# Early loads of x into buffers of spent weights, and an earlier turn of one tile, in a fused cross-attention and feed-forward kernel

## The chip, the cores and the metric

One core of one Trainium2 chip runs the whole program. The metric is the device time of one execution in microseconds (us), from a few runs of the same kernel; the profile shown here is of one further execution. The core's engines are named as the profile names them: PE (TensorE, with PEld for its weight loads), DVE (VectorE), ACT (ScalarE), POOL (GpSimd) and SP (SyncE, which here only issues DMAs).

## The reference, cut to what matters

```python
def xattn(query, key_value, key_mask, Wq, bq, Wk, bk, Wv, bv, Wo, bo):
    Q, K, V = query @ Wq + bq, key_value @ Wk + bk, key_value @ Wv + bv
    scores = einsum('bqh,bkh->bqk', Q, K) / sqrt(512)
    scores = where(key_mask[:, None, :], scores, -1e9)
    return einsum('bqk,bkh->bqh', softmax(scores), V) @ Wo + bo

def ffn(x, theta, phi, theta_noise, phi_noise):
    real = x @ cos(theta + theta_noise)
    imag = x @ sin(phi + phi_noise)
    return sqrt(real * real + imag * imag)

x = x + xattn(layernorm(x), ctx, mask, Wq, ..., bo)    # x: 2 x 2048 x 512, ctx: 2 x 77 x 512
x = x + ffn(layernorm(x), theta, phi, theta_noise, phi_noise)
```

## The kernel before

The 4096 rows of x are cut into 8 groups of 512 rows (group m is batch m % 2, block m // 2), and a group into 4 tiles of 128 rows. A prologue folds the weights: Wq and the keys become a 512 x 77 matrix a_keys for each batch, V and Wo become vw, and the cosines and sines become pairs of half-precision matrices w_hi and w_lo. In the prologue Wq lies in the buffer wqT, Wo in wo, theta and phi in angle_w[0] and angle_w[1], and the rounded turns of the angles in turns. None of these five is needed once the matrices made from it stand.

After that, each group m goes through two halves. In the attention half x is scaled and split into two half-precision parts on ACT (high_x, L916) and DVE (low_x, L1230), turned by a DMA transpose into xnT (transpose_x, L322), multiplied by a_keys on PE (score_product, L660), made into probabilities, split again (low_probs, L1182), turned into pT (transpose_probs, L316) and multiplied by vw (attend, L573 and L575); DVE adds the old x (residual, L1192) and gets x2. In the second half x2 is normalised on DVE, POOL and ACT, split into h_split (ACT L906 and L910, then low_half, L1223), turned into hT by a DMA transpose (transpose_h, L309), multiplied by the two matrix pairs on PE (feed, L597 to L599; feed_and_score, L673 to L677, which mixes score products of another group in), squared on ACT, added on DVE, rooted and stored.

The order is written out by hand for each engine. PE's step n does the second half of group n: tiles 0 and 1, then, mixed in, attend of group n + 1 (its four tiles between the products) and the scores of group n + 2. Step 1 is first_step (L701), steps 2 to 6 are step (L716), and group 7 closes. ACT, DVE and POOL have a step of their own for each n, which prepares the normalised tiles of group n + 1, the probabilities of group n + 2 and the split x of groups n + 2 and n + 3.

SP issues every DMA transpose, every store and most loads, one after the other; each transpose waits at the head of SP's list for its input (lo_made, p_lo_made or xn_lo_made), and whatever stands behind it waits too. In step 1 the order is: pT of group 2, tile 0 of x of group 3, tile 2 of h of group 1, tiles 1 to 3 of x of group 3, tile 3 of h of group 1, the store of group 0. From step 2 on it is: pT of group n + 1, tiles 2 and 3 of h of group n, tiles 2 and 3 of x of group n + 2, the store of group n - 1, then tiles 0 and 1 of h of group n + 1 and of x of group n + 3 in turn.

The x of a group is one load of 1 MB. Before the steps SP issues group 2 (L364, after x2_made has 4), group 3 (L370, after sine_made has 4) and group 4 (L375, after x2_made has 8). Groups 5, 6 and 7 are issued by ACT in its steps 1, 2 and 3 (L1040 to L1042), after the probabilities, when all four tiles of x2 of group n + 2 are made, since they go into buffers that these residuals read: group 5 into xb[0], group 6 into x_more (which is angle_w[1]), group 7 into xb[1].

Of the kernel before, what the change touches and what calls it, by code (L numbers as in the profile page):

```python
# [34 lines left out]
F32 = mybir.dt.float32  # L35
# [10 lines left out]
CH = DIM // P  # L46
TILES = 4
# [24 lines left out]
def build(nc, x, xT, ctxT, mask, Wk, WqT, Wv, Wo, bq, bk, bv, bo, theta, theta_noise, phi, phi_noise, out):  # L72
    with ExitStack() as ctx:
# [104 lines left out]

        x_more = angle_w[1][:, :].rearrange("p (j d) -> p j d", j=TILES)
        x2_more = angle_n[1][:, :].rearrange("p (j d) -> p j d", j=TILES)  # L180
        x_of = [xb[0], xb[1], xb[0], x_more, xb[1], xb[0], x_more, xb[1]]
        x2_of = [(x2[0], x2[1], x2_more)[m % 3] for m in range(GROUPS)]
        xn_split = angle_n[0][:, :].bitcast(F16).rearrange("p (j s d) -> p j s d", j=TILES, s=2)
        xnT = angle_w[0][:, :].bitcast(F16).rearrange("p (j s c r) -> p j s c r", j=TILES, s=2, c=CH)
# [75 lines left out]
        @block.sync  # L260
        def _(sp):
            def load_x(m):
                sp.dma_start(x_of[m][:, :, :], x[m % 2, m // 2]).then_inc(x_loaded[m], 16)

            def load_xT(batch, blk):
                sp.dma_start(xTb[:, :, :], xT[batch, blk]).then_inc(xT_loaded, 16)

            def load_theta(c):
                cols_ = slice(DIM * c, DIM * c + DIM)
                sp.dma_start(angle_w[0][:, cols_], theta[:, cols_]).then_inc(ld_theta[c], 16)  # L270
                sp.dma_start(angle_n[0][:, cols_], theta_noise[:, cols_]).then_inc(ld_theta[c], 16)

            def load_phi(half):
                cols_ = slice(HALF * half, HALF * half + HALF)
                sp.dma_start(angle_w[1][:, cols_], phi[:, cols_]).then_inc(ld_phi[half], 16)

            def load_second_x(j):
                sp.dma_start(xb[1][:, j, :], x[1, 0, :, j, :]).then_inc(ld_second_x[j], 16)

            sp.dma_start(ctx_t[:, :, :], ctxT).then_inc(ld_ctx, 16)  # L280
            for half in range(2):
                chunks = slice(CH // 2 * half, CH // 2 * half + CH // 2)
                sp.dma_start(wk[:, chunks, :], Wk[:, chunks, :]).then_inc(ld_wk[half], 16)
            for k in range(CH):
                sp.dma_start(wqT[:, k, :], WqT[:, k, :]).then_inc(ld_wq[k], 16)
            load_xT(0, 0)
            load_x(0)
            sp.dma_start(wv[:, :, :], Wv).then_inc(ld_wv, 16)
            sp.dma_start(wo[:, :, :], Wo).then_inc(ld_wo, 16)
            load_second_x(0)  # L290
            load_second_x(1)
            load_theta(0)
            load_theta(1)
            load_second_x(2)
            load_second_x(3)
            load_theta(2)
            load_theta(3)
            load_phi(0)
            sp.wait_ge(scores_mm, 1)
            load_xT(1, 0)  # L300
            load_phi(1)

            def transpose_h(m, tiles):


                for j in tiles:
                    sp.wait_ge(lo_made, TILES * m + j + 1)
                    sp.sem_inc(transposes_sent, 1)
                    sp.dma_start_transpose(hT[j][:, :, :, :].rearrange("p s c r -> p (s c) r"),  # L309
                                           h_split[j][:, :, :].rearrange("p s d -> p (s d)")).then_inc(hT_ready[j], 16)  # L310

            def transpose_probs(m):

                sp.wait_ge(p_lo_made, m)
                sp.sem_inc(transposes_sent, 1)
                sp.dma_start_transpose(pT[:, :, :], p_split[:, :, :].rearrange("p t s -> p (t s)")).then_inc(pT_ready, 16)  # L316

            def transpose_x(m, tiles):

                for j in tiles:  # L320
                    sp.wait_ge(xn_lo_made, TILES * (m - 3) + j + 1)
                    sp.dma_start_transpose(xnT[:, j, :, :, :].rearrange("p s c r -> p (s c) r"),  # L322
                                           xn_split[:, j, :, :].rearrange("p s d -> p (s d)")).then_inc(xnT_ready[j], 16)

            def step(n):

                if n < LAST:
                    if n > 1:
                        sp.wait_ge(att_mm, TILES * (n + 1))
                    transpose_probs(n + 1)  # L330
                if n == 1:
                    sp.wait_ge(scores_mm, 3)
                    transpose_x(3, [0])
                transpose_h(n, [2])
                if n > 1:
                    transpose_h(n, [3])
                if n == 1:
                    transpose_x(3, [1, 2, 3])
                elif n + 2 < GROUPS:
                    transpose_x(n + 2, [2, 3])  # L340
                if n == 1:
                    transpose_h(n, [3])
                sp.wait_ge(result_made, n)
                sp.dma_start(out[(n - 1) % 2, (n - 1) // 2], result[:, :, :]).then_inc(stored, 16)
                if n < LAST:
                    transpose_h(n + 1, [0])
                if n + 3 < GROUPS:
                    sp.wait_ge(scores_mm, n + 3)
                    transpose_x(n + 3, [0])
                if n < LAST:  # L350
                    transpose_h(n + 1, [1])
                if n + 3 < GROUPS:
                    transpose_x(n + 3, [1])

            transpose_h(0, [0])
            transpose_h(0, [1])
            transpose_h(0, [2])
            sp.wait_ge(scores_mm, 2)
            load_xT(0, 1)
            sp.wait_ge(vw_hi_ready, 1)  # L360
            sp.dma_start(vw_stack[1][REST - KEYS:REST, :, :],
                         vw_stack[0][0:KEYS, :, :]).then_inc(vw_stacked, 16)
            sp.wait_ge(x2_made, TILES)
            load_x(2)  # L364
            sp.wait_ge(vw_lo_ready, 1)
            sp.dma_start(vw_stack[0][KEYS:P, :, :], vw_lo[0:P - KEYS, :, :]).then_inc(vw_stacked, 16)
            sp.dma_start(vw_stack[1][0:REST - KEYS, :, :], vw_lo[P - KEYS:KEYS, :, :]).then_inc(vw_stacked, 16)
            transpose_probs(1)
            sp.wait_ge(sine_made, 4)
            load_x(3)  # L370
            transpose_h(0, [3])
            transpose_h(1, [0])
            transpose_h(1, [1])
            sp.wait_ge(x2_made, TILES * 2)
            load_x(4)  # L375
            for n in range(1, GROUPS):
                step(n)
            for j in range(TILES - 1):
                sp.wait_ge(result_made, LAST + j + 1)
                sp.dma_start(out[1, BLOCKS - 1, :, j, :], result[:, j, :]).then_inc(stored, 16)  # L380
            for half in range(2):
                cols_ = slice(HALF_DIM * half, HALF_DIM * half + HALF_DIM)
                sp.wait_ge(result_made, LAST + TILES + half)
                sp.dma_start(out[1, BLOCKS - 1, :, TILES - 1, cols_], result[:, TILES - 1, cols_]).then_inc(stored, 16)
            sp.wait_ge(stored, 16 * (LAST + TILES + 1))
# [432 lines left out]
        def _(act):  # L818
# [188 lines left out]
            def step(n):  # L1007

                q, r = n + 2, n + 3
                square(n - 1, 3, 1)  # L1010
                if n == 1:
                    high_x(3, 0)
                    high_x(3, 1)
                if n > 1:
                    high_half(n, 3)
                if q < GROUPS:
                    high_x(q, 2)
                    high_x(q, 3)
                square(n, 0, 0)
                square(n, 0, 1)  # L1020
                if n == 1:
                    high_half(1, 3)
                roots(n - 1)
                square(n, 1, 0)
                square(n, 1, 1)
                if r < GROUPS and n > 1:
                    high_x(r, 0)
                    high_x(r, 1)
                high_half(n + 1, 0)
                square(n, 2, 0)  # L1030
                if r < GROUPS and n == 1:
                    high_x(r, 0)
                high_half(n + 1, 1)
                square(n, 2, 1)
                if r < GROUPS and n == 1:
                    high_x(r, 1)
                if q < GROUPS:
                    exps(q)
                    high_probs(q)
                if n + 4 < GROUPS:  # L1040
                    act.wait_ge(x2_made, TILES * (n + 2))
                    act.dma_start(x_of[n + 4][:, :, :], x[n % 2, (n + 4) // 2]).then_inc(x_loaded[n + 4], 16)  # L1042
                square(n, 3, 0)
                high_half(n + 1, 2)
# [471 lines left out]
```

## Time and profile before

| | |
|---|---|
| runs | 245.49 us median of 3 (245.43 to 247.49) |
| profiled execution, its own time | 245.06 us |
| its span, first to last instruction | 243.3 us |
| PE busy | 230.7 us, 95% of the span |
| DVE busy | 182.9 us, 75% |
| ACT busy | 158.4 us, 65% |
| POOL busy | 83.8 us, 34% |
| granted TensorE clock | 1.00 over the whole span |
| moved by DMA | 44.82 MB |

Times in a trace count from the first instruction of the span. A matmul of 512 columns shows as 0.38 us, but the next one starts 0.22 us after it: matmuls overlap in the array, and the time that PE takes for a run of them is read from start to start. A DMA has three times: the issue on the queue that sends it (a row of SP or ACT), its length (how long the queue is held), and the landing, counted from the issue.

### The profile page before, as it was taken

Reading aid. Unit: us, or ns where it says so; the run is one execution under the profiler, and the core shown is the slowest. Engines: PE = TensorE matmul, PEld = TensorE weight load, DVE = VectorE, ACT = ScalarE, POOL = GpSimd, SP = SyncE. Lnnn points to the kernel's source line nnn. Section 1 sums busy time; section 2 is a strip of 40 time slices with the busy share of each in tenths; the row PEclk is TensorE's granted clock in tenths of the full one; section 3 lists DMA queues with packets and bytes.
Section 4 is the critical chain, followed back from the end, with each engine's and each line's share of the span. In section 5 each row is a group of like instructions: output and inputs, shape, how many; then the busy total and the mean of one; then the engine's idle time right before and its main releaser. Section 6 shows DMA issues by size and latency. Waiting matters only on the chain.

```text
span 243.3 us, 4118 instructions
## 1 busy us (share of the span) xinstructions
PE 230.7 (95%) x1342; PEld 123.3 (51%) x1342; DVE 182.9 (75%) x363; ACT 158.4 (65%) x275; POOL 83.8 (34%) x188
## 2 busy tenths in 40 slices
PE   6899899999999799986999999999999999999993
PEld 2899438347544354443445544444455444444472
DVE  1676899988899888698967997799738771946543
ACT  2232788972657858795599369946991699065633
POOL 1002176810529274325432643074305130614000
PEclk9999999999999999999999999999999999999999
DMA  7999989999156964997579566976782444233542
GB/s 188 376 420 385 383 281 167 131 354 261 30 143 166 190 210 84 232 206 216 89 210 207 146 172 172 215 193 155 129 164 74 151 87 89 109 106 63 168 161 87
DMA packets 69935, 44.82 MB, mean 184 GB/s; under 512 B 63670, under 2 KB 63926, under 8 KB 67485
## 3 DMA queue, kind: packets, MB, share of 16 engines
q1 hardware_dynamic: 68533, 40.22, 63.3%
q10 hardware_dynamic: 1096, 3.33, 4.4%
q0 software_dynamic: 288, 1.05, 2.6%
q8 instruction: 8, 0.13, 0.2%
q14 instruction: 10, 0.08, 0.1%
HBM read 20.42 MB, written 8.39 MB: 118 GB/s over the span
## 4 chain that ended last, share of the span: by engine, by line
PE 33%; DVE 20%; DMA 17%; SPq 12%; POOL 7%; issue 6%; ACT 5%; POOLq 0%; DVEq 0%; ACTq 0%
DMA angle_n<-in_theta_noise 7%; DMA xb<-in_x 4%; SPq L316 4%; DMA angle_w<-angle_n 3%; PE re L597 3%; PE re L598 3%; PE re L599 3%; SPq L309 3%; DVE stats L1198 3%; DVE x L1192 3%; PE im L597 2%; PE im L598 2%; PE im L599 2%; PE score_bank L660 2%; DVE h_split L1223 2%
## 5 line engine op out<-in xcount | busy, mean ns | idle before, releaser
L449 POOL TENSOR_TENSOR veps<-mv,eps 128x1 f32<-128x1 f32 x28 | 18.0, 641 | 72.4 <-DVE mv L1205 72.4
L906 ACT ACTIVATE h<-x,shift,rstd 128x512 f32<-128x512 f32 x20 | 16.2, 810 | 37.7 <-POOL shift L456 37.7
L660 PE MATMUL score_bank<-a_split,angle_w 128*128 128x77 f16 x240 | 37.8, 199 | 2.5 <-DMA angle_w<-angle_n 2.5
L597 PE MATMUL re<-w_hi,hT 128*128 128x512 f16 x96 | 36.4, 379 | 0.1
L599 PE MATMUL re<-w_hi,hT 128*128 128x512 f16 x96 | 36.4, 379 | 0.0
L598 PE MATMUL re<-w_lo,hT 128*128 128x512 f16 x96 | 36.4, 379 | 0.0
L1223 DVE SCALAR_TENSOR_TENSOR h_split<-h,h_split 128x512 f16<-128x512 f32 x32 | 21.8, 683 | 14.4 <-ACT h_split L910 13.6
L597 PE MATMUL im<-w_hi,hT 128*128 128x512 f16 x84 | 31.8, 379 | 0.0
L599 PE MATMUL im<-w_hi,hT 128*128 128x512 f16 x84 | 31.8, 379 | 0.0
L598 PE MATMUL im<-w_lo,hT 128*128 128x512 f16 x84 | 31.8, 379 | 0.0
L660 PEld LDWEIGHTS score_bank<-a_split,angle_w 128*128 128x128 f16 x240 | 22.2, 98 | 11.8 <-DMA angle_w<-angle_n 3.1
L1244 DVE TENSOR_TENSOR wk<-sq_re,sq_im 128x512 f32<-128x512 f32 x27 | 18.6, 689 | 4.7 <-ACT sq_im L932 3.3
L910 ACT ACTIVATE h_split<-h 128x512 f16<-128x512 f32 x28 | 17.6, 630 | 0.9
L453 POOL TENSOR_TENSOR rstd<-veps,minus_half 128x1 f32<-128x1 f32 x28 | 18.0, 643 | 0.0
L1198 DVE BATCH_NORM_STATS2 stats<-x 128x6 f32<-128x512 f32 x24 | 16.6, 690 | 0.5
L1192 DVE SCALAR_TENSOR_TENSOR x<-att,inv_total,xb 128x512 f32<-128x512 f32 x16 | 11.9, 741 | 6.3 <-PE att L575 6.2
L932 ACT ACTIVATE sq_im<-im 128x512 f32<-128x512 f32 x28 | 16.3, 583 | 0.2 <-PE im L677 0.2
L932 ACT ACTIVATE sq_re<-re 128x512 f32<-128x512 f32 x27 | 15.6, 578 | 0.8 <-DVE angle_n L1192 0.8
L597 PEld LDWEIGHTS re<-w_hi,hT 128*128 128x128 f16 x96 | 9.4, 98 | 12.6 <-DMA hT<-h_split 1.7
L599 PEld LDWEIGHTS re<-w_hi,hT 128*128 128x128 f16 x96 | 9.4, 98 | 11.3
L598 PEld LDWEIGHTS re<-w_lo,hT 128*128 128x128 f16 x96 | 9.4, 98 | 11.0 <-issue 0.2
L677 PE MATMUL im<-w_hi,hT 128*128 128x512 f16 x36 | 13.7, 380 | 0.0
(213 smaller groups left out, 526.5 us busy)
## 6 DMA issues: line engine op xcount, KB each, us to landing
out_rows<-wv SPq DMA_DIRECT2D x7, 1024.0 KB, 3.9
xTb<-in_xT SPq DMA_DIRECT2D x3, 1024.0 KB, 9.2
xb<-in_x SPq DMA_DIRECT2D x3, 1024.0 KB, 8.6
xb<-in_x ACTq DMA_DIRECT2D x2, 1024.0 KB, 6.1
wk<-in_Wk SPq DMA_DIRECT2D x2, 512.0 KB, 6.0
wqT<-in_WqT SPq DMA_DIRECT2D x4, 256.0 KB, 7.3
wv<-in_Wv SPq DMA_DIRECT2D x1, 1024.0 KB, 12.8
wo<-in_Wo SPq DMA_DIRECT2D x1, 1024.0 KB, 16.0
```

The costliest lines, as they stand in the source:

```text
L449: nc.gpsimd.tensor_tensor(veps2[:, j:j + 1], mv2[:, j, 1:2], eps[:, 0:1], ALU.add).then_inc(eps2_added, 1)
L453: nc.gpsimd.tensor_tensor(rstd2[:, j:j + 1], veps2[:, j:j + 1], minus_half[:, 0:1], ALU.pow).then_inc(rstd2_made, 1)
L597: nc.tensor.matmul(bank_[:, :], hT[j][:, 0, k, :], w_hi[part][:, k, :], start=(k == 0), stop=False)
L598: nc.tensor.matmul(bank_[:, :], hT[j][:, 0, k, :], w_lo[part][:, k, :], start=False, stop=False)
L599: last = nc.tensor.matmul(bank_[:, :], hT[j][:, 1, k, :], w_hi[part][:, k, :], start=False, stop=(k == CH - 1))
L660: last = nc.tensor.matmul(score_bank[:, KEYS * tile:KEYS * tile + KEYS], xnT[:, tile, term // 2, k, :], a_split[term % 2][:, k, KEYS * bat ...
L910: nc.scalar.activation(h_split[j][:, 0, :], h[j % 2][:, :], ACT.Copy, scale=H_SCALE).then_inc(hi_made, 1)
L932: nc.scalar.activation((sq_re, sq_im)[part][j % 2][:, :], (re_bank, im_bank)[part][j % 2][:, :], ACT.Square, scale=UNSCALE).then_inc((re_s ...
L1192: nc.vector.scalar_tensor_tensor(out=x2_of[m][:, j, :], in0=att_bank[j % 2][:, :], scalar=inv_total[:, j:j + 1], in1=x_of[m][:, j, :], op0 ...
L1198: nc.vector.bn_stats(stats2[:, j, :], x2_of[m][:, j, :]).then_inc(stats2_made, 1)
L1223: nc.vector.scalar_tensor_tensor(out=h_split[j][:, 1, :], in0=h[j % 2][:, :], scalar=H_SCALE, in1=h_split[j][:, 0, :], op0=ALU.mult, op1=A ...
L1244: nc.vector.tensor_tensor(power[:, j, :], sq_re[j % 2][:, :], sq_im[j % 2][:, :], ALU.add).then_inc(power_made, 1)
```

## The change

The x of groups 2, 3, 4 and 5 goes into wqT, wo, turns and x_more (angle_w[1], where phi was); groups 6 and 7 go into xb[0] and xb[1]. SP issues groups 2 to 5, each after a wait that tells that its new buffer is spent: a_mm for Wq, vw_mm for Wo, angle_ready for the turns, sine_made for phi. The load of group 4 moves ahead of tile 0 of h of group 1, and that of group 5 from ACT to SP, behind tile 1 of h of group 1. ACT keeps groups 6 and 7 at their places in steps 2 and 3, and waits there for x2_made of 4 and 8. The DMA transpose of tile 2 of h of group 1 leaves step 1 of SP and stands ahead of it, behind a wait for att_mm of 8 (the last attend of group 1, which PE does after its last reading of tile 2 of group 0).

```diff
-        x_of = [xb[0], xb[1], xb[0], x_more, xb[1], xb[0], x_more, xb[1]]
+        x_of = [xb[0], xb[1], wqT, wo, turns[:, :].bitcast(F32).rearrange("p (j d) -> p j d", j=TILES), x_more, xb[0], xb[1]]
...
                 if n == 1:
                     sp.wait_ge(scores_mm, 3)
                     transpose_x(3, [0])
-                transpose_h(n, [2])
+                else:
+                    transpose_h(n, [2])
...
-            sp.wait_ge(x2_made, TILES)
+            sp.wait_ge(a_mm, CH)
             load_x(2)
...
             transpose_probs(1)
-            sp.wait_ge(sine_made, 4)
+            sp.wait_ge(vw_mm, 2)
             load_x(3)
             transpose_h(0, [3])
+            sp.wait_ge(angle_ready, 4)
+            load_x(4)
             transpose_h(1, [0])
             transpose_h(1, [1])
-            sp.wait_ge(x2_made, TILES * 2)
-            load_x(4)
+            sp.wait_ge(sine_made, 4)
+            load_x(5)
+            sp.wait_ge(att_mm, TILES * 2)
+            transpose_h(1, [2])
...
-                if n + 4 < GROUPS:
-                    act.wait_ge(x2_made, TILES * (n + 2))
+                if n > 1 and n + 4 < GROUPS:
+                    act.wait_ge(x2_made, TILES * (n - 1))
                     act.dma_start(x_of[n + 4][:, :, :], x[n % 2, (n + 4) // 2]).then_inc(x_loaded[n + 4], 16)
```

## Rows read from the trace of the kernel before

**Rows 1.** Timeline of PE, rows with idle time: start, us, what [idle <- releaser]

```profile
81.56 0.39 PE L673 MATMUL re<-w_hi,hT 128*128 128x512 f16 x1 [1.33 <-DMA hT<-h_split]
...
111.36 0.21 PE L660 MATMUL score_bank<-a_split,angle_w 128*128 128x77 f16 x1 [1.96 <-DMA angle_w<-angle_n]
...
160.37 0.21 PE L660 MATMUL score_bank<-a_split,angle_w 128*128 128x77 f16 x1 [0.50 <-DMA angle_w<-angle_n]
```

**Rows 2.** Timeline of PE, single matmuls

```profile
61.22 0.38 PE L597 MATMUL im<-w_hi,hT 128*128 128x512 f16 x1
...
69.28 0.38 PE L597 MATMUL re<-w_hi,hT 128*128 128x512 f16 x1
...
94.96 0.38 PE L597 MATMUL re<-w_hi,hT 128*128 128x512 f16 x1
...
122.37 0.38 PE L597 MATMUL re<-w_hi,hT 128*128 128x512 f16 x1
...
135.54 0.20 PE L660 MATMUL score_bank<-a_split,angle_w 128*128 128x77 f16 x1
...
146.55 0.38 PE L597 MATMUL re<-w_hi,hT 128*128 128x512 f16 x1
```

**Rows 3.** Timeline of SP, DMA issues: start, us that SP is held, what

```profile
70.22 0.33 SPq L263 DMA_DIRECT2D xb<-in_x  x1
...
90.41 1.23 SPq L309 DMA_TRANSPOSE hT<-h_split  x1
...
99.84 4.10 SPq L316 DMA_TRANSPOSE pT<-p_split  x1
...
131.64 2.72 SPq L322 DMA_TRANSPOSE angle_w<-angle_n  x2
```

**Rows 4.** The line that turns pT: issue times in ns, min/median/max

```profile
L316 SPq DMA_TRANSPOSE pT<-p_split x7: 1232/1272/4497, 53.0 to 198.3; - x7
```

**Rows 5.** DMA issues by line: KB each, median us to landing

```profile
xb<-in_x ACTq DMA_DIRECT2D x2, 1024.0 KB, 6.1
...
angle_w<-angle_n SPq DMA_TRANSPOSE x20, 3.3
```

**Rows 6.** Timeline of DVE

```profile
70.70 0.68 DVE L1223 SCALAR_TENSOR_TENSOR h_split<-h,h_split 128x512 f16<-128x512 f32 x1
...
92.13 0.91 DVE L1151 SCALAR_TENSOR_TENSOR logits<-score_bank,factor,c_keys 128x77 f32<-128x77 f32 x4 [1.72 <-PE score_bank L660]
...
103.02 0.69 DVE L1223 SCALAR_TENSOR_TENSOR h_split<-h,h_split 128x512 f16<-128x512 f32 x1 [1.05 <-ACT h_split L910]
...
113.37 0.75 DVE L1192 SCALAR_TENSOR_TENSOR x<-att,inv_total,angle_w 128x512 f32<-128x512 f32 x1 [0.93 <-PE att L575]
...
133.94 0.75 DVE L1192 SCALAR_TENSOR_TENSOR x<-att,inv_total,xb 128x512 f32<-128x512 f32 x1 [1.76 <-PE att L575]
```

**Rows 7.** Timeline of ACT, rows with idle time

```profile
98.69 0.60 ACT L932 ACTIVATE sq_re<-re 128x512 f32<-128x512 f32 x1 [0.83 <-DVE angle_n L1192]
...
101.51 0.81 ACT L906 ACTIVATE h<-angle_n,shift,rstd 128x512 f32<-128x512 f32 x1 [0.38 <-POOL shift L456]
```

**Rows 8.** The transpose of tile 3 of h of group 0: issue, and landing

```profile
L309 SPq DMA_TRANSPOSE hT<-h_split x1: 1231/1231/1231, 55.3 to 55.3; - x1
...
DMA to landing us min/median/max: 5.7/5.7/5.7
```

**Rows 9.** The transpose of tile 2 of h of group 0: issue, and landing

```profile
L309 SPq DMA_TRANSPOSE hT<-h_split x1: 1233/1233/1233, 44.7 to 44.7; - x1
...
DMA to landing us min/median/max: 3.1/3.1/3.1
```

**Rows 10.** The chain that ended last, three pieces: start, us, what

```profile
46.02 0.57 SPq L266
...
47.68 8.60 DMA xb<-in_x
...
106.75 4.57 DMA angle_w<-angle_n
```

## The prediction

> **What bounds the kernel now.** I read the busy shares first (PE 95% of the span), then the timeline of PE for its idle rows, then the timeline of SP and of DVE for what PE waited for. Behind the prologue PE hardly pauses: three rows show it idle for longer than 0.4 us for a DMA transpose [rows 1]. What these pauses cost is read from the lengths of PE's steps. A step starts with the first product of tile 0: step 1 at 69.28, step 2 at 94.96, step 3 at 122.37, step 4 at 146.55 [rows 2]. So step 1 lasts 25.68 us, step 2 27.41, step 3 24.18. All three hold the same matmuls, and step 3 has no idle row, so 24.18 is the step without a pause. Step 1 loses 1.50 us (before 81.56, to tile 2 of h of group 1), step 2 loses 3.23 (1.96 of it before 111.36, to tile 2 of x of group 4; the rest just ahead of it, to pT and to tile 2 of h), and step 4 loses 0.50 at 160.37 [rows 1]. Together 5.2 us. More than that the change can't win in the steps: the rest is PE at work.
>
> **Why the three pauses are there.** In step 1 tile 2 of h is ready on DVE at 70.70 + 0.68 = 71.38 [rows 6], but SP has the load of group 4 at 70.22 [rows 3], then pT and a tile of x ahead of it, so the turned tile reaches PE only at 81.5. In step 2 the transpose of pT holds SP for 4.10 us at 99.84 [rows 3], where the median of the seven is 1.27 [rows 4]. What differs is a load: ACT sends x of group 5 as soon as the last residual ends, just before ACT's next work at 98.69 [rows 7], and such a load lands after 6.1 us [rows 5], about when SP is let go (99.84 + 4.10 = 103.94). All that stands behind pT on SP moves by 2.8 us, and the last of it lands at 106.75 + 4.57 = 111.32 [rows 10], where PE stands idle.
>
> **The change part by part.** *Loads of groups 2 and 3.* Their waits become weaker, their places on SP stay. Group 2 goes out at 47.68 [rows 10], behind the copy of vw that needs vw_hi_ready; the wait taken away was already over. I cost both at 0, as nothing moves.
>
> *Load of group 4* goes from 70.22 to behind the transpose of tile 3 of group 0, so to about 55.3 + 1.2 = 56.5 [rows 8]. SP has nothing else to send until h of group 1 is made, so SP's time is free. What it could hurt is the transpose just ahead of it: that tile lands at 55.3 + 5.7 = 61.0 [rows 8] and PE uses it at 61.22 [rows 2], with 0.2 us to spare. Bounds: 0, as the transpose at 44.7 landed after 3.1 us [rows 9] with a load right behind it at 46.02 [rows 10]; and 4.0, if the tile lands only with the new load and that takes the 8.60 us of the load at 47.68 [rows 10] (56.5 + 8.6 = 65.1 against 61.0). I take 0, since the row at 44.7 is the same pair of neighbours.
> The Trainium skill (DMA: Bandwidth & Descriptors, section "Two DMAs through the same engine are not ordered") speaks against this: descriptors of one queue start in order but are pipelined, and a later one may be finished while an earlier one has not yet written. By that rule the tile could be held by the load behind it, which is the mechanism of the slower rival below; the pair at 44.7 doesn't bear it out (3.1 us), and the sum would be 4.0 us higher where it did.
>
> *Load of group 5* leaves ACT's step 1 and is sent by SP behind tile 1 of h of group 1, at 70.2 at the latest, where the load of group 4 stood [rows 3]. Tile 2 of h then goes out at 71.4 into the tail of this load. Bounds for its landing: 74.5 (3.1 us, rows 9) and 78.8 (if it lands only with the load, and that takes 8.6 us as at 47.68, rows 10). PE wants it at 81.56 - 1.50 = 80.06, so either is in time: step 1 gets its 1.50 us back. The new wait for att_mm is over by then, as PE does that attend before 69.28. pT of group 2 and tile 0 of x of group 3 stand behind it on SP as before, and tiles 1 to 3 of x move up by one transpose, 1.3 us (half of the 2.72 for two, rows 3). ACT is rid of its wait for the last residual: 0.83 us of idle time [rows 7].
>
> *What is late next, step 2.* PE would start it at 94.96 - 1.50 = 93.46. Its first tile was sent at 90.41 [rows 3] by a DVE that didn't wait for PE, and lands some 3.1 us later, at 93.5: just in time, no spare time left. DVE waits 1.72 us for the scores at 92.13 [rows 6], so from there on DVE can follow PE's 1.50. ACT can't do so fully, but with 0.83 and the 0.38 at 101.51 [rows 7] gone, it brings tile 3 of h to DVE 1.21 us sooner: 103.02 becomes 101.81 [rows 6]. That tile is ready at 102.50, holds SP for 1.3 us to 103.80, and tile 2 of x follows and lands after 3.3 us [rows 5], at 107.10. PE wants it 13.17 us into its step (135.54 - 122.37, rows 2): at 106.63. So 0.47 us of the pause stays, and step 2 gives back 3.23 - 0.47 = 2.76.
>
> *Step 3.* It had no pause because the one in step 2 had given the others time. Now PE starts it at 93.46 + 24.18 + 0.47 = 118.11, 4.26 sooner, but DVE comes only 1.21 + 0.93 = 2.14 sooner (0.93 was its wait for PE at 113.37, rows 6). ACT still sends a load here, that of group 6, and pT is held behind it as in step 2 of before. Tile 2 of x was sent at 131.64 [rows 3], landing at 134.94; 2.14 sooner is 132.80. PE wants it at 118.11 + 13.17 = 131.28. A new pause of 1.52 us.
>
> *Step 4.* It starts at 118.11 + 24.18 + 1.52 = 143.81. DVE's work for it hangs on the first residual at 133.94, behind 1.76 us of waiting for PE [rows 6], so it can come up to 3.9 us sooner (2.14 + 1.76); the tile that ended the idle time at 160.37 then lands at 156.5, and PE wants it at 143.81 + 13.17 = 156.98. The 0.50 goes. Behind step 4 no load is sent, and I count nothing.
>
> **Sum.** 1.50 + 2.76 - 1.52 + 0.50 = 3.24 us off the profiled execution: 245.06 becomes 241.8 (245.06 is the span of 243.3 and 1.8 around it). The median of the runs stands 0.43 above the profiled execution, so I predict 242.2 for the median.
>
> **The rivals.**
> *All 5.2 us go* (240.3). For it: pT is held for 4.1 us only while an ACT load lands, and if the load of group 6 leaves the steps alone, step 3 has no new pause. Against: that load stands where it stood, and DVE was the late one in steps 1 and 2.
> *Only the tile moved out of step 1 counts* (243.2 to 244.5, say 244.0): PE gets its 1.50 back, but in step 2 DVE and ACT don't follow, because the work that makes tiles 2 and 3 is what is late, and the load was only beside it. For it: the idle time of DVE at 103.02 ends with ACT, not with a DMA [rows 6]. Against: the 4.10 us at 99.84.
> *Slower, by the load of group 4*: it lands on the tail of the transpose at 55.3, tile 3 of group 0 comes up to 4.0 us late, PE stands idle at 61.22, and all that feeds DVE (two attends and the scores of group 2) comes behind that. At the full price 242.2 + 4.0 = 246.2. It decides from a delay of 3.5 us on (0.2 to spare and the 3.24 won). For it: 0.2 us to spare. Against: the pair at 44.7.
> *The change doesn't do what it says*: true for two of the four loads, which stay where they are; the forecast holds this already.
>
> **How the numbers follow.** Forecast (241.2 to 243.2) 0.58; all of it (240.3) 0.15; only the moved tile (244.0) 0.20; slower by the load (246.2) 0.07. A measurement of this kernel tells about 1% from no change, 2.45 us, so faster by over 1% means under 243.04. That is nearly all of the forecast (0.54) and all of the full gain: 0.69. Slower by over 1%, over 247.9, needs more than the full price of the last rival: 0.03. The rest, 0.28, is within 1%. The range goes from the full gain to the case of the moved tile alone: 240.2 to 244.4. It leaves out the slower rival and the ends of the others.
>
> **What would show it.** Right: no idle row of PE before the third tile of step 1; pT of group 3 held for about 1.3 us instead of 4.10; step 2 within 0.3 of 24.7; a pause of 1 to 2 us in step 3, before the scores that read tile 2 of x, with pT of group 4 held for about 4 us; step 4 at 24.2. Wrong: step 3 as long as step 4 without a pause (then the gain is near 5), an idle row of PE at 61 (the load of group 4), or step 2 still at 26 us or more with pT held for 1.3 us (then DVE and ACT were the bound, and the load wasn't).

## The result, and the profile after

The changed kernel takes 243.34 us in the median of 7 runs (242.31 to 243.89), the kernel before 245.49 in 7 runs beside it: a ratio of 0.989 with a 95% interval of 0.985 to 0.993. The forecast was 242.2. The profiled execution took 243.09 us with a span of 241.3, against 245.06 and 243.3: 1.97 us less, where the steps of the forecast added up to 3.24. Of the kernel with the moved tile alone, steps and landings are read from a second profile, since the TensorE clock fell during the first.

The lines of the changed kernel stand five lower in the code of PE, DVE, ACT and POOL: L602 is what L597 was, L665 what L660 was. Here are the rows of PE with idle time, as in [rows 1]: start, us, what, and in brackets the idle time and what ended it.

```profile
62.45 0.39 PE L602 MATMUL im<-w_hi,hT 128*128 128x512 f16 x1 [1.07 <-DMA hT<-h_split]
...
109.30 0.21 PE L665 MATMUL score_bank<-a_split,angle_w 128*128 128x77 f16 x1 [1.11 <-DMA angle_w<-angle_n]
...
134.20 0.21 PE L665 MATMUL score_bank<-a_split,angle_w 128*128 128x77 f16 x1 [0.37 <-DMA angle_w<-angle_n]
```

The idle time at 81.56 is gone, and so is that at 160.37. The one at 111.36 is down from 1.96 to 1.11. A new one stands at 62.45, in front of the products that [rows 2] show at 61.22 without any. The one at 134.20 is the pause that was forecast for step 3, smaller. Now the first products of steps 1 to 5 (timeline of PE, as in [rows 2]):

```profile
70.52 0.38 PE L602 MATMUL re<-w_hi,hT 128*128 128x512 f16 x1
...
94.69 0.38 PE L602 MATMUL re<-w_hi,hT 128*128 128x512 f16 x1
...
120.32 0.38 PE L602 MATMUL re<-w_hi,hT 128*128 128x512 f16 x1
...
145.22 0.38 PE L602 MATMUL re<-w_hi,hT 128*128 128x512 f16 x1
...
169.38 0.38 PE L602 MATMUL re<-w_hi,hT 128*128 128x512 f16 x1
```

The differences are the lengths of the steps, and they say where the time went. Step 4 of before ended at 171.38.

| | before | after | forecast change | measured change |
|---|---|---|---|---|
| start of step 1 | 69.28 | 70.52 | 0 | +1.24 |
| step 1 | 25.68 | 24.17 | -1.50 | -1.51 |
| step 2 | 27.41 | 25.63 | -2.76 | -1.78 |
| step 3 | 24.18 | 24.90 | +1.52 | +0.72 |
| step 4 | 24.83 | 24.16 | -0.50 | -0.67 |
| sum | | | -3.24 | -2.00 |

The four steps together gave back 3.24 us (1.51 + 1.78 - 0.72 + 0.67), to the hundredth what was forecast, but that is luck: step 2 gave back 0.98 less, the new pause of step 3 cost 0.80 less, and step 4 gave back 0.17 more. What is left of the miss is the 1.24 ahead of step 1. The timeline of SP has the causes (start, us that SP is held, what; as in [rows 3]):

```profile
55.86 1.23 SPq L309 DMA_TRANSPOSE hT<-h_split  x1
57.13 0.60 SPq L263 DMA_DIRECT2D turns<-in_x  x1
...
72.23 1.23 SPq L309 DMA_TRANSPOSE hT<-h_split  x1
...
99.58 1.23 SPq L316 DMA_TRANSPOSE pT<-p_split  x1
...
104.92 3.04 SPq L322 DMA_TRANSPOSE angle_w<-angle_n  x2
...
123.33 4.00 SPq L316 DMA_TRANSPOSE pT<-p_split  x1
```

The load of group 4 stands at 57.13, behind tile 3 of h of group 0. Tile 2 of h of group 1 goes out at 72.23. The pT of group 3 holds SP for 1.23 us, as forecast, where it was 4.10 [rows 3]; the pT of group 4, which still has a load by ACT in front of it, holds it for 4.00. Two landings, each from the view of one line in a short window; first tile 3 of h of group 0, sent at 55.86 (as in [rows 8]):

```profile
L309 SPq DMA_TRANSPOSE hT<-h_split x1: 1232/1232/1232, 55.9 to 55.9; - x1
...
DMA to landing us min/median/max: 6.5/6.5/6.5
```

It lands at 62.40 instead of 61.01, and PE starts on it at 62.45. The spare time of 0.2 us was all there was. Next is tile 2 of x of group 4, sent at 104.92, for which PE waits at 109.30:

```profile
L322 SPq DMA_TRANSPOSE angle_w<-angle_n x1: 1319/1319/1319, 104.9 to 104.9; - x1
...
DMA to landing us min/median/max: 4.3/4.3/4.3
```

It takes 4.3 us to land, where the forecast had taken 3.3. What DVE and ACT did ahead of it (timelines, as in [rows 6, 7]), first DVE:

```profile
102.85 0.69 DVE L1228 SCALAR_TENSOR_TENSOR h_split<-h,h_split 128x512 f16<-128x512 f32 x1 [1.05 <-ACT h_split L915]
```

And ACT:

```profile
98.53 0.58 ACT L937 ACTIVATE sq_re<-re 128x512 f32<-128x512 f32 x1
...
101.34 0.81 ACT L911 ACTIVATE h<-angle_n,shift,rstd 128x512 f32<-128x512 f32 x1 [0.38 <-POOL shift L461]
```

ACT's 0.83 us of waiting ahead of 98.69 [rows 7] is gone with its load, but its 0.38 us behind POOL stayed, and DVE makes the low half of tile 3 at 102.85, only 0.17 us sooner than before.

### The profile page after: what moved, and what is told of

It is laid out like the page before. It is cut to its first block, busy times and chain, and to the rows that moved or that the text cites. A ratio compares the mean times of both kernels' runs of the same rounds, so it can differ in the third digit from the quotient of the medians.

```text
span 241.3 us, 4118 instructions
## 1 busy us (share of the span) xinstructions
PE 231.3 (96%) x1342; PEld 123.2 (51%) x1342; DVE 183.3 (76%) x363; ACT 158.0 (65%) x275; POOL 85.1 (35%) x188
## 4 chain that ended last, share of the span: by engine, by line
PE 41%; DMA 16%; DVE 15%; ACT 10%; SPq 8%; issue 4%; POOL 4%; POOLq 0%; DVEq 0%; ACTq 0%
DMA angle_n<-in_theta_noise 7%; PE im L602 4%; PE re L602 4%; PE im L604 4%; PE re L604 4%; PE re L603 4%; PE im L603 4%; DMA angle_w<-in_phi_noise 3%; DMA hT<-h_split 3%; PE score_bank L665 3%; SPq L316 2%; PE im L678 2%; PE im L682 2%; PE im L680 2%; DVE stats L1203 2%
## 5 line engine op out<-in xcount | busy, mean ns | idle before, releaser
L665 PE MATMUL score_bank<-a_split,angle_w 128*128 128x77 f16 x240 | 37.8, 199 | 1.5 <-DMA angle_w<-angle_n 1.5
L602 PE MATMUL re<-w_hi,hT 128*128 128x512 f16 x96 | 36.4, 379 | 0.0
L602 PE MATMUL im<-w_hi,hT 128*128 128x512 f16 x84 | 31.8, 379 | 1.1 <-DMA hT<-h_split 1.1
L604 PE MATMUL im<-w_hi,hT 128*128 128x512 f16 x84 | 31.8, 379 | 0.0
L665 PEld LDWEIGHTS score_bank<-a_split,angle_w 128*128 128x128 f16 x240 | 22.3, 98 | 10.9 <-DMA angle_w<-angle_n 2.1
L602 PEld LDWEIGHTS re<-w_hi,hT 128*128 128x128 f16 x96 | 9.4, 98 | 12.2 <-DMA hT<-h_split 1.1
L602 PEld LDWEIGHTS im<-w_hi,hT 128*128 128x128 f16 x84 | 8.2, 98 | 11.2 <-DMA hT<-h_split 1.6
```

What stands on the lines that cost most here:

```text
L602: nc.tensor.matmul(bank_[:, :], hT[j][:, 0, k, :], w_hi[part][:, k, :], start=(k == 0), stop=False)
L604: last = nc.tensor.matmul(bank_[:, :], hT[j][:, 1, k, :], w_hi[part][:, k, :], start=False, stop=(k == CH - 1))
L665: last = nc.tensor.matmul(score_bank[:, KEYS * tile:KEYS * tile + KEYS], xnT[:, tile, term // 2, k, :], a_split[term % 2][:, k, KEYS * bat ...
```

## The experiments

Each kernel was compared with the kernel before on the same chip. The kernel before had medians of 245.5 to 247.3 us in these comparisons, so across them the ratios are compared rather than the microseconds. A pause below is read from start to start, so it can be a little over the idle time that a row shows.

**The moved tile alone.** The kernel before, with tile 2 of h of group 1 sent ahead of step 1, and every load where it was.

```diff
             load_x(4)
+            sp.wait_ge(att_mm, TILES * 2)
+            transpose_h(1, [2])
...
-                transpose_h(n, [2])
+                else:
+                    transpose_h(n, [2])
```

> The kernel before with the turn of tile 2 of h of group 1 moved ahead of step 1 on SP, and every load of x where it was (group 5 still by ACT). Theory (two causes: the place of the tile makes the pause in step 1, the load on ACT's queue makes that in step 2, and behind it DVE, ACT and the transposes set the pace): step 1 is 24.2 us long, pT of group 3 is still held for about 4 us, but DVE follows PE by about 1.4 us, so step 2 is 27 to 28 us long and 1.0 to 1.5 us stay: 244.0 to 244.5. Rival (the moved tile is the whole of the change): as fast as the changed kernel, 243.3.

Measured: 246.47 us in the median of 12 runs, ratio 1.001 (0.997 to 1.005). No gain that a run can tell. I took that for a gain given back in step 2, and the same kernel ran again for a second profile.

> The kernel before with only tile 2 of h of group 1 moved, unaltered from its first run, for a second profile. Theory (the tile's gain is taken back in step 2, because the transposes behind the load by ACT come when they came before): step 1 at 24.2 to 24.4 us, step 2 at 28.3 to 29.0 us, its last transpose of x of group 4 issued at 106.4 to 107.0 us as in the kernel before (106.75). Rival (the first run's long step 2 was only its execution): step 2 at 27.4 us or less, as in the kernel before, and 1 us or more left.

Its profiled execution took 244.59 us, and the theory fell. Steps 1 to 4 start at 69.67, 93.84, 121.34 and 145.52: step 1 lasts 24.17, step 2 27.50 and step 3 24.18. So step 1 has its 1.50 us back and step 2 is as long as before, within 0.1. The transposes followed PE (timeline of SP):

```profile
98.73 4.02 SPq L316 DMA_TRANSPOSE pT<-p_split  x1
102.86 2.63 SPq L309 DMA_TRANSPOSE hT<-h_split  x2
105.55 2.70 SPq L322 DMA_TRANSPOSE angle_w<-angle_n  x2
```

pT is held for 4.02 us again, yet tile 2 of x of group 4 goes out at 105.55, where it was 106.75 [rows 10]: 1.2 us sooner. By this profile the tile alone is worth some 1.4 us in steps 1 to 3, with a start of step 1 that is 0.39 later; by the runs between a loss of 1.1 and a gain of 0.7.

The first profile shows what lies between the two. PE waits four times in its step 2, for 3.8 us together, the last time for 2.04, and 1.2 us later the granted clock falls to 0.50 (1.2 GHz); it stays there from 112.8 to 116.2 and is 1.00 (2.4 GHz) before and behind (the row of the last wait, then stretches of that profile: us, busy time of PE, PEld, DVE, ACT and POOL, granted clock, DMA share, GB/s):

```profile
111.53 0.21 PE L663 MATMUL score_bank<-a_split,angle_w 128*128 128x77 f16 x1 [2.04 <-DMA angle_w<-angle_n]
...
104.00:112.70 8.70, 4.91 (x38) 2.24 (x37) 7.25 (x13) 5.56 (x7) 4.46 (x7) 1.00 1.07 178
112.80:116.10 3.30, 3.30 (x15) 1.49 (x14) 2.01 (x4) 1.93 (x3) 0.33 (x2) 0.50 0.68 278
116.20:130.00 13.80, 13.35 (x71) 6.05 (x69) 10.85 (x24) 10.58 (x22) 5.58 (x16) 1.00 0.71 141
```

Over the whole execution one such stretch lowers the mean clock by 0.007, and 0.993 is just what many runs show: 8 of these 12 had a mean below 0.995, against 8 of the 29 of the kernel before. The other four took 244.29 to 245.13, median 244.55, against 245.38 for the other 21. So at an equal clock the tile alone is worth about 0.8 us, and the 1.001 is mostly a matter of the clock. Whether the waits of step 2 bring the clock down isn't shown: the profile of the kernel before has waits of 0.65 and 1.96 there and keeps its clock. But of the 99 runs with a clock on record of the kernels in which a load by ACT holds pT in step 2 (the kernel before, this one, and group 5 by ACT), 43 had a mean below 0.995, and of the 79 of the others 9.

**The loads alone.** The changed kernel with tile 2 of h of group 1 back in step 1.

```diff
-            sp.wait_ge(att_mm, TILES * 2)
-            transpose_h(1, [2])
...
-                else:
-                    transpose_h(n, [2])
+                transpose_h(n, [2])
```

> The changed kernel with tile 2 of h of group 1 back at its old place in step 1; the loads are those of the change. Theory: step 1 keeps a pause of 1.5 us before its third tile, pT of group 3 is held for 1.3 us and not 4.1, step 2 is 24.5 to 25.5 us long instead of 27.4, step 3 has a pause of 0.5 to 1.4: 243.2 to 244.0, so most of the gain without the moved tile. Rival (the moved tile is the whole of the change): 245.5, as before.

Measured: 244.40 us (12 runs), ratio 0.994 (0.991 to 0.997). The idle rows of PE up to 90 us:

```profile
62.25 0.39 PE L599 MATMUL im<-w_hi,hT 128*128 128x512 f16 x1 [1.02 <-DMA hT<-h_split]
...
82.14 0.39 PE L675 MATMUL re<-w_hi,hT 128*128 128x512 f16 x1 [0.85 <-DMA hT<-h_split]
```

The tile's pause is back at 82.14 and step 1 lasts 25.20. Step 2 lasts 26.16, longer than expected. The changed kernel is 1.06 us below this one in the median. The pause at 62 us is here too, so it doesn't come from the tile.

**The load of group 4 later.** The changed kernel, with that load behind tile 0 of h of group 1 and nothing right behind tile 3 of h of group 0.

```diff
             transpose_h(0, [3])
+            transpose_h(1, [0])
             sp.wait_ge(angle_ready, 4)
             load_x(4)
-            transpose_h(1, [0])
```

> The changed kernel with the load of group 4 sent one transpose later, behind tile 0 of h of group 1 (at about 66 us instead of 57), so that it no longer stands right behind tile 3 of group 0. Theory: that tile lands at about 61.0 and PE's idle time at 62 us goes, but the pace from there is set by DVE and the transposes, which were only 0.8 us late: 242.4 to 243.0. Rival (PE's 1.2 us there come through to the end in full): 242.1. Second rival (the load ahead of the tile was slow by chance, the load behind it has no part): the idle time stays and so does 243.3.

Measured: 243.04 us (6 runs), ratio 0.989 (0.985 to 0.993), the changed kernel's own. The load goes out at 66.00, and PE still waits for tile 3:

```profile
62.18 0.39 PE L602 MATMUL im<-w_hi,hT 128*128 128x512 f16 x1 [0.76 <-DMA hT<-h_split]
```

So the pause doesn't need the load behind the tile. The landings show more: the tile lands 1.0 to 1.1 us after the load of group 3 that is sent just ahead of it, in each of 13 profiles (before: 59.99 and 61.01; after: 61.30 and 62.40; here 61.12 and 62.14). From its issue, the tile takes 5.7 to 6.9 us in the eight profiles with the load of group 4 right behind it (middle 6.2), 5.7 to 6.3 in the five without it (middle 5.9). The load ahead of it goes out between 54.3 and 55.5, from execution to execution.

**Group 5 by ACT again.** The changed kernel, but ACT sends group 5 in step 1, at the place of before, into the new buffer and without a wait.

```diff
-            sp.wait_ge(sine_made, 4)
-            load_x(5)
...
-                if n > 1 and n + 4 < GROUPS:
-                    act.wait_ge(x2_made, TILES * (n - 1))
+                if n + 4 < GROUPS:
+                    if n > 1:
+                        act.wait_ge(x2_made, TILES * (n - 1))
                     act.dma_start(...)
```

> The changed kernel with the load of group 5 sent by ACT in its step 1 again, at its old place, but into the free buffer and without the wait for the last residual. Theory: pT of group 3 is held for about 4 us again, step 2 is 27 to 28 us long, and the time goes back to 244.2 to 245.0. Rival (the load on ACT's queue is beside the point, only the wait of ACT or the moved tile counted): 243.3.

Measured: 245.12 us (12 runs), ratio 0.998 (0.995 to 1.001). The load on ACT's queue, and then the pT of group 3 on SP's:

```profile
97.74 0.36 ACTq L1046 DMA_DIRECT2D angle_w<-in_x  x1
```

```profile
99.39 3.94 SPq L316 DMA_TRANSPOSE pT<-p_split  x1
```

ACT waits for nothing here, and pT is held for 3.94 us all the same; step 2 lasts 27.48. So it is the load in flight that holds pT, not ACT's wait ahead of it. Between this kernel and the changed one lie 1.78 us in the medians, most of the 2.15 that the change is worth.

**Quiet loads.** The changed kernel with no load by ACT at all: SP sends groups 6 and 7 in steps 1 and 2, behind the last transposes of each, where nothing on its list is due for some microseconds.

```diff
+                if n in (1, 2):
+                    sp.wait_ge(x2_made, TILES * n)
+                    load_x(n + 5)
                 sp.wait_ge(result_made, n)
...
-                if n > 1 and n + 4 < GROUPS:
-                    act.wait_ge(x2_made, TILES * (n - 1))
-                    act.dma_start(x_of[n + 4][:, :, :], x[n % 2, (n + 4) // 2]).then_inc(x_loaded[n + 4], 16)
```

> The changed kernel with no load of x on ACT's queue: SP sends group 6 behind tile 3 of h of group 1 (at about 84 us) and group 7 in its step 2 behind tile 3 of x of group 4 (at about 108 us), where SP has nothing to turn for some us. Theory (a load on ACT's queue just ahead holds pT for 4 us and makes what pauses there are in steps 3 and 4): pT of groups 4 and 5 is held for 1.3 us, step 3 is 24.2 us long instead of 24.9, and 0.5 to 0.9 us are won on the changed kernel: ratio to before 0.985 to 0.988. Rival (the chain of DVE and ACT sets the pace there, whatever the loads do): as the changed kernel, 0.989.

Measured: 241.36 us (240.82 to 242.99, 6 runs), ratio 0.978 (0.973 to 0.983), better than either case had it. Step 3 has no pause (24.17 us). The same kernel again:

> The changed kernel with groups 6 and 7 sent by SP at quiet places, unaltered from its first run (ratio 0.978, 0.973 to 0.983). If that run shows what the quiet loads are worth, the ratio is 0.974 to 0.983 again. If it was lucky in its executions, as the same kernel with the load of group 4 later (0.986) would have it, the ratio is 0.983 to 0.988. In both cases step 3 has no pause (24.2 us) and pT of groups 3, 4 and 5 hold SP for 1.3 us.

Measured: 241.94 us (241.35 to 244.99, 6 runs), ratio 0.984 (0.978 to 0.990). That is just inside the second case, so the first run was a little lucky, though the two intervals overlap. The two medians are the lowest of the study, below both given kernels: 1.6 to 2.2% off the kernel before. Part of this is the clock again: 15 of the 27 runs of the kernel before in these two comparisons had a mean below 0.995, and 1 of the 12 here. Among the others the medians are 241.36 against 245.55, and 241.70 against 244.91 (three runs only): 1.3 to 1.7%.

The pause at 62 us was 1.88 us in the first profile and 0.25 in the second, in one and the same kernel. Step 1 starts 1.94 us sooner in the second, but step 2 only 0.93, as PE then waits for the first tile of step 2. SP sends that tile behind the load of group 6 and the store of group 0, and it lands after 3.56 us, where it took 3.05 in the changed kernel:

```profile
94.53 0.39 PE L605 MATMUL re<-w_hi,hT 128*128 128x512 f16 x1 [0.52 <-DMA hT<-h_split]
```

So the place of the load of group 6 is not quite free either. The view of the line that turns pT, in the second run (as in [rows 4]):

```profile
L316 SPq DMA_TRANSPOSE pT<-p_split x7: 1231/1262/1277, 53.3 to 195.4; - x7
```

The longest of the seven is 1.28 us; it was 4.50 [rows 4]. With no load on ACT's queue, pT is never held.

**Quiet loads and the load of group 4 later; quiet loads with the tile in step 1 again.** Two combinations, run side by side. The first joins two edits above; the second takes the moved tile back out of the quiet kernel.

> The changed kernel with two edits together: the load of group 4 behind tile 0 of h of group 1, and groups 6 and 7 sent by SP where nothing of its list is due (no load by ACT). If the place of the load of group 4 costs nothing, as its own run said, this is the kernel with quiet loads again: ratio 0.976 to 0.983, pause at 62 us of 0.5 to 1.5 us. If it costs, and only ACT's loads had hidden that, the ratio is 0.970 to 0.975 and the pause at 62 us is under 0.3 us. In both cases pT of groups 4 and 5 hold SP for 1.3 us.

Measured: 242.59 us (6 runs), ratio 0.986 (0.981 to 0.990), pause at 62 us 0.77. The ratio is above both cases, so the later place is no gain here either.

> The changed kernel with quiet loads of groups 6 and 7, but tile 2 of h of group 1 turned in step 1 again, as in the kernel before. Theory: the tile's pause in step 1 (1.0 us with the early loads) comes back, and nothing behind it is late any more that could take the gain away, so the tile is worth what it shows: 1.0 us, ratio 0.981 to 0.986. Rival: the tile's gain is given back in step 2 (which PE then starts earlier, while the transposes come no sooner), as with ACT's loads in place: ratio 0.976 to 0.980, and step 2 shorter than 25.0 us against 25.5 with the tile moved.

Measured: 244.16 us (12 runs), ratio 0.992 (0.988 to 0.996). Slower than the theory said, and far from the rival's time. The tile's pause is back:

```profile
82.53 0.39 PE L678 MATMUL re<-w_hi,hT 128*128 128x512 f16 x1 [1.31 <-DMA hT<-h_split]
```

Steps 1 and 2 together last 51.74 us against 49.84 in the kernel beside it, 1.9 us; the medians differ by 1.57, though the place of the load of group 4 differs too. Of the 1.9, 1.47 is the tile's pause and 0.65 a longer wait for the first tile of step 2; step 2 gives back 0.23 (24.93 against 25.16). That first tile comes behind the load of group 6 and the store, as above, but here a read of instructions (told below) also starts at 91.81, in its flight, and it takes 5.52 us to land; what each of them costs isn't settled. So step 2 is as short as the rival had it, but the moved tile keeps most of its gain.

**The read that meets the transposes.** The remaining pause in step 2 waits for a transpose that takes 4.3 us instead of 3.3. The DMA view of the changed kernel from 106 to 109.4 us (mean share of the 16 DMA engines in tenths, and GB/s, in 40 slices; then the queues):

```profile
DMA  7459999999999000010000100099999999999999
GB/s 160 82 100 172 220 419 217 193 172 136 69 21 12 0 0 0 9 9 9 9 9 9 12 9 9 9 226 289 289 292 289 254 289 289 289 289 289 295 289 289
...
q1 hardware_dynamic: 1993, 0.50, 122.0%
q8 instruction: 1, 0.02, 1.6%
```

From slice 13 to slice 26, 1.1 us, the DMA engines are nearly empty (0 to 12 GB/s) although the transposes sent at 104.92 and after are not done. In the window lies one packet of the queue "instruction", 16 KB: it starts at 106.47 and occupies one DMA engine for 0.88 us. By this reading the others have nothing to do until that engine has caught up. The test moves this read: nine idle-time matmuls of 512 columns, whose results nothing reads, become 36 of 128 columns, so that PE's list of instructions is read at other times.

```diff
-                for _ in range(n):
-                    nc.tensor.matmul(re_bank[1][:, :], warm[:, 0:P], warm[:, :], start=True, stop=True)
+                for _ in range(4 * n):
+                    nc.tensor.matmul(re_bank[1][:, 0:P], warm[:, 0:P], warm[:, 0:P], start=True, stop=True)
```

> The changed kernel with PE's nine filler matmuls of 512 columns each replaced by four of 128, so that PE runs 27 more instructions of the kind in the same time; every later 16 KB read of the instruction queue then comes about 27 matmuls (some 4 us) earlier against the work. In the changed kernel such a read of 0.9 us on one DMA engine starts at 106.5, and the two transposes in flight land after 4.9 and 4.3 us. Theory (that read holds them): it starts at about 102, tile 2 of x of group 4 lands after about 3.3 us, step 2 is 24.6 to 25.0 us long instead of 25.6, and of the 0.6 to 1.0 us some may come back as a pause in step 3: ratio 0.985 to 0.988. Rival (two transposes sent close together take that long): they land after 4.3 us or more wherever the read is, and the time is that of the changed kernel, 0.989.

Measured: 244.77 us (12 runs), ratio 0.993 (0.989 to 0.998). The read now comes at 102.63, ahead of the transposes. The same view over their flight, from 105.2 to 108.6 us, has no gap and no packet of that queue:

```profile
DMA  9899999999998986899999999999995689999999
GB/s 202 148 214 208 226 202 202 199 223 214 208 175 157 220 151 133 187 214 211 223 196 235 199 217 205 220 196 169 175 193 112 142 187 220 226 211 202 235 181 223
...
q1 hardware_dynamic: 2671, 0.67, 102.3%
```

Tile 2 of x of group 4 lands after 3.3 us, and step 2 lasts 24.60 instead of 25.63. But the next reads moved as well. One starts at 126.94 in step 3, among the transposes that follow the load of group 6, and PE waits there three times (idle rows of PE):

```profile
131.12 0.39 PE L578 MATMUL att<-vw_stack,pT 128*128 128x512 f16 x1 [0.26 <-DMA pT<-p_split]
...
131.91 0.39 PE L678 MATMUL re<-w_hi,hT 128*128 128x512 f16 x1 [0.18 <-DMA hT<-h_split]
...
134.77 0.21 PE L665 MATMUL score_bank<-a_split,angle_w 128*128 128x77 f16 x1 [0.90 <-DMA angle_w<-angle_n]
```

Step 3 lasts 26.20. A later read starts at 214.35, while the transpose of the first tile of the last group is in flight: it lands after 4.0 us instead of 3.0, and PE waits 0.89 at 217.64. That the delay goes with the read is thus shown, and it is no gain: the reads hit other places.

**All three edits** (the load of group 4 later, quiet loads, the moved reads):

> The three together: load of group 4 one transpose later, groups 6 and 7 sent by SP in quiet places, and the shorter fillers. Theory: steps 1 to 5 are 24.2 to 24.7 us long each, ratio 0.982 to 0.985. Rival (PE's pauses come back elsewhere): 0.988.

Measured: 243.08 us (6 runs), ratio 0.986 (0.980 to 0.992), between the two cases. Steps 1 to 3 last 24.18, 24.58 and 24.18, the shortest of all, yet the runs are not below the quiet kernel's. PE waits 0.4 us for the first tile of the last group there, with a read at 212.11 in the flight of its transpose (3.3 us), which the quiet kernel doesn't have. Whether that is all of the difference isn't shown.

**The changed kernel again**, unaltered, beside the last four:

> The changed kernel unaltered, beside the three others on the same chip: 0.989 again, step 2 of 25.6 us, step 3 of 24.9. If tile 3 of h of group 0 came late by its neighbours alone, PE idles at 62 us again by about 1.2; if by the chance of one execution, by less.

Measured: 243.57 us (6 runs), ratio 0.987 (0.980 to 0.994). Its profiled execution took 242.09 us, 1.0 less than the first one: the pause at 62 us is 0.88, and steps 2 and 3 last 25.24 and 24.59. What differs between two executions of one kernel is thus as large as the terms that the forecast missed.

## Why the prediction came out as it did

The time lies in the stated range, but not near the middle: 243.34 is in the band of the second rival (243.2 to 244.5, only the moved tile) and just above the forecast's own (241.2 to 243.2). The time alone would have spoken for that rival; the experiments speak against it. Of the signs named in advance, four came (no idle row before the third tile of step 1, pT of group 3 at 1.23, pT of group 4 at 4.00, step 4 at 24.16), two did not (step 2 at 25.63, a pause of 0.72 in step 3), and one of the signs of being wrong is there, the idle row at 62.45. Two slips in the working cost nothing: 65.1 less 61.0 is 4.1 and not 4.0, and the trace of the kernel before has a fourth idle row above 0.4 us (0.65 at 107.44, tile 2 of h of group 2), whose time is in the length of step 2 all the same.

*The 1.50 us of step 1* came back as forecast: step 1 lasts 24.17, and the runs without the moved tile show its pause again.

*"I take 0"* for the load of group 4 is the first step that failed, less by that load than by the spare time in front of it. The tile had 0.2 us to spare in one execution of the kernel before, and lands 1.0 to 1.1 us after the load of group 3. Whatever brings that load later is paid by PE. The pause at 62 us was 0.2 to 1.9 us in the eight profiles with the load of group 4 right behind the tile, and 0.3 to 0.9 in the three that have the new buffers and that load later; the kernel with the tile alone, whose loads are those of before, has 0.45. So part of the 1.24 us is the spread of the prologue, part may be the change; how it divides isn't settled. The slower rival's mechanism, a tile that lands only with the load behind it, is not what happens: 62.40 against 64.88 in the changed kernel. By the Trainium skill (DMA: Bandwidth & Descriptors, section "Two DMAs through the same engine are not ordered") a later transfer may be finished while an earlier one has not yet written. No run here shows that: from 30 us on, no DMA of SP landed ahead of one that SP had sent before it, in any profile.

*The 4.10 us of pT* were read rightly, cause and end: 1.23 without a load by ACT ahead of it, 3.94 and 4.02 with one. In the runs the load of group 5 counts most: 0.998 with it on ACT's queue, 0.989 without (244.93 and 243.22 among the runs with a mean clock of 0.995 or more, so this is not the clock).

*"ACT brings tile 3 of h to DVE 1.21 us sooner"* was too much. ACT's 0.38 behind POOL stayed, which leaves 0.83. The late start took nearly all of that: SP sends the first tile of step 2 at 91.17, 0.76 behind the 90.41 of [rows 3]. By DVE's row 0.17 was left, so 0.93 was won, and not 1.21.

*"Lands after 3.3 us"* is the term that I could have known better. 3.3 is the median of 20 transposes [rows 5]; the row of this very one stood in [rows 10] with 4.57 us, and it takes 4.1 to 4.8 in every profile here in which a read of instructions falls beside it, 3.3 in the two in which none does. The later issue (1.12) and the longer landing (1.04) against a PE that is 1.23 late make 0.93 more, and 0.47 + 0.93 = 1.40 is about what step 2 shows (25.63 - 24.18 = 1.45).

*The new pause of step 3* is there, behind a pT held for 4.00 us, but at 0.72 instead of 1.52: PE comes 2.21 us later than forecast (120.32 against 118.11), the tile only 1.35 later (134.15 against 132.80). It goes when ACT's loads go (24.17 and 24.18 in the two quiet profiles).

*Step 4* lost its pause, as forecast.

*The rivals.* "Only the moved tile counts" is refuted from both sides: the tile alone gives 1.001 (0.8 us at an equal clock, of the 2.15), the loads alone 0.994. "All 5.2 us go" is not what this change does, but its condition was right: with no load by ACT in the steps, pT is never held, and steps 1 to 4 last 98.0 and 98.6 us together, against 102.1 before and 96.7 without any pause.

## What to carry to other kernels

A transfer on another queue can hold a DMA transpose at the head of its own queue, and with it all that is sent behind: look for issues of one line that hold the queue three times as long as the median, and move the load, not the transposes. Take the landing time of a transfer on the path from its own row, not from the median of its line, and look for what else the DMA engines did in that window. Where a wait has 0.2 us to spare in one execution, count on paying the spread of what precedes it, which here was up to 1.6 us between two executions of one kernel. Where the runs and a profile disagree, compare the granted clock of both before anything else.

## What the runs showed of the hardware

The engines' instructions are read by the same DMA engines as the data: eight packets of 16 KB in the changed kernel's profile, each 0.9 to 1.1 us on one DMA engine. The transposes of tile 3 of h and tile 2 of x in step 2, where such a read falls into their flight, land after 4.1 to 4.9 us instead of 3.2 to 3.3, with the DMA engines nearly empty in between; that it waits for that one engine is my reading, and only that the delay goes with the read is shown. And a transpose sent right behind a load of 1 MB on the same queue (tile 3 of h of group 0 behind the load of group 3) landed 1.0 to 1.1 us after that load in 13 profiles of 13.
